# Counting edges with 32 columns of ones instead of 64 in a two-layer graph network

### What is the reference?

```python
# x: (6250, 256); src, dst: 206250 edges sorted by dst; edge_attr_64: (206250, 64), all float32
def _L0_gnn_ref(node_features, edge_index, edge_features, W1, b1, W2, b2):
    tgt = edge_index[1]
    agg = jax.ops.segment_sum(edge_features, tgt, num_segments=N_NODES)
    counts = jax.ops.segment_sum(jnp.ones((edge_features.shape[0],)), tgt, num_segments=N_NODES)
    agg = agg / jnp.maximum(counts, 1.0)[:, None]
    combined = jnp.concatenate([agg, node_features], axis=1)
    h = jax.nn.relu(combined @ W1 + b1)          # 320 -> 512
    return h @ W2 + b2                           # 512 -> 256

h = jnp.maximum(_layernorm(x), 0.0)
x = x + _L0_gnn_ref(h, edge_index, edge_attr_64, ...)
h = jnp.maximum(_layernorm(x), 0.0)
x = x + _L1_gnn_ref(h, src, dst, ...)            # mean of h over the sources of each node's edges
```

### Which lines change?

The block of ones has `CW` = 32 columns instead of 64, so a group's counts are 32 equal rows in PSUM and in `acc` instead of 64. Where all 64 partitions of inverse counts are needed, `inverse` clamps the 32 rows twice, once into each half of `deg`.

```diff
+    CW = 32
...
-        ones_top = ones[:, :].bitcast(BF16).rearrange("p (n d) -> p n d", d=2)[:, 0:FE, 1]
+        ones_top = ones[:, :].bitcast(BF16).rearrange("p (n d) -> p n d", d=2)[:, 0:CW, 1]
...
-                            ins = pe.matmul(bank[g % PARTS][lo:lo + FE, 0:WIN], ones_top, oneh_top[:, g % PARTS, c0 + c, :],
+                            ins = pe.matmul(bank[g % PARTS][lo:lo + CW, 0:WIN], ones_top, oneh_top[:, g % PARTS, c0 + c, :],
                                             start=(c0 + c == 0), stop=(c0 + c == CH - 1))
...
                 v = deg[:, half * P:(half + 1) * P]
-                dve.tensor_scalar(v, acc[FE:P, bass.ds((2 * i + q) * NM + half * P, P)], 1.0, None, ALU.max)
+                for r in range(0, FE, CW):
+                    dve.tensor_scalar(v[r:r + CW, :], acc[FE:FE + CW, bass.ds((2 * i + q) * NM + half * P, P)], 1.0, None,
+                                      ALU.max)
                 dve.drain()
                 dve.reciprocal(v, v)
...
                     if q % 2 == 0:
-                        add_window(acc[:, :], start, sums).then_inc(s_added[q], 1)
+                        add_window(acc[0:FE + CW, :], start, sums[0:FE + CW, :]).then_inc(s_added[q], 1)
                     else:
                         add_window(acc[0:FE, :], start, sums[FE:P, :])
-                        add_window(acc[FE:P, :], start, sums[0:FE, :]).then_inc(s_added[q], 1)
+                        add_window(acc[FE:FE + CW, :], start, sums[0:CW, :]).then_inc(s_added[q], 1)
```

More of the change, by code:

```diff
@@ L949, in edge_sums @@
                     pe.matmul(into[0:FE, 0:WIN], edg[:, q, c, :], oneh[:, k, c, :], start=(c == 0), stop=(c == CH - 1))
-                    ins = pe.matmul(into[FE:P, 0:WIN], ones_top, oneh_top[:, k, c, :], start=(c == 0),
+                    ins = pe.matmul(into[FE:FE + CW, 0:WIN], ones_top, oneh_top[:, k, c, :], start=(c == 0),
                                     stop=(c == CH - 1))
@@ L1574, in any_group @@
                         dve.wait_ge(a_sum, g * NW + w + 1)
-                        add_window(acc[:, :], w * WIN, bank[0][:, 0:WIN])
+                        add_window(acc[0:FE + CW, :], w * WIN, bank[0][0:FE + CW, 0:WIN])
                         dve.drain()
```

### What did one profiled run look like?

One profiled execution on the slowest core, in us unless ns is written; L12 is line 12 of the kernel. 1 busy time (PEld: TensorE's weight loads), 2 busy tenths in 40 slices (PEclk: granted clock), 3 DMA queues, 4 the chain that ended last, 5 costly groups with the idle time before them and its releaser, 6 DMA issues.

```text
span 1184.1 us, 29759 instructions
## 1 busy us (share of the span) xinstructions
PE 1110.3 (94%) x11455; PEld 805.4 (68%) x11455; DVE 794.4 (67%) x1853; ACT 500.2 (42%) x965; POOL 491.8 (42%) x464
## 2 busy tenths in 40 slices
PE   3799999999999996999999998999999999989998
PEld 2677777777777774667676774667576667746665
DVE  6867888887856677767666664666666666746662
ACT  5445645333114555444444443444344444424441
POOL 3111111110004660665665645566556657365600
PEclk9879999999999997999999998999999999989999
DMA  8766655555552220323232322223222323122300
GB/s 261 217 194 203 196 160 161 160 160 164 173 187 65 62 65 30 88 85 90 81 90 77 90 60 80 81 86 90 71 87 82 88 80 90 59 82 84 86 14 18
DMA packets 70826, 127.13 MB, mean 107 GB/s; under 512 B 11798, under 2 KB 31978, under 8 KB 70700
## 3 DMA queue, kind: packets, MB, share of 16 engines
q1 hardware_dynamic: 51820, 75.25, 20.7%
q0 software_dynamic: 18880, 50.20, 14.7%
HBM read 112.46 MB, written 12.95 MB: 106 GB/s over the span
## 4 chain that ended last, share of the span: by engine, by line
PE 85%; DVE 5%; ACT 3%; another core or an unknown queue 2%; DVEq 2%; issue 2%; DMA 1%; ACTq 0%; SPq 0%
PE bank L1208 33%; PE couples L1201 10%; PE couples L1031 9%; PE bank L1227 7%; PE bank L976 7%; PE bank L988 6%; PE bank L970 2%; PE bank L1239 2%; PE bank L1219 2%; PE couples L1036 2%; PE couples L941 1%; ACT areg L839 1%; PE couples L976 1%; DVE oreg L1639 1%
## 5 line engine op out<-in xcount | busy, mean ns | idle before, releaser
L621 POOL DMA_INDIRECT wide<-h_table,aggn x360 | 396.1, 1100 | 287.6 <-PE couples L1201 173.5
L1208 PE MATMUL bank<-hreg,areg 128*128 128x512 f16 x1911 | 473.1, 385 | 1.0 <-issue 1.0
L839 ACT ACTIVATE areg<-couples 128x784 bf16<-128x784 f32 x312 | 256.5, 824 | 392.0 <-PE couples L1201 343.1
L1208 PEld LDWEIGHTS bank<-hreg,areg 128*128 128x128 bf16 x1911 | 246.8, 144 | 102.1 <-issue 7.3
L1639 DVE TENSOR_TENSOR hids<-iota,kreg 128x1024 bf16<-128x1024 f16 (+1 forms) x312 | 182.3, 626 | 134.5 <-PE couples L1201 121.7
L1639 DVE TENSOR_TENSOR oreg<-iota,kreg 128x1024 bf16<-128x1024 f16 (+1 forms) x312 | 182.1, 625 | 54.8 <-PE couples L1201 36.2
L1031 PEld LDWEIGHTS couples<-oreg,kreg 128*64 128x64 f32 x3232 | 121.4, 146 | 63.8 <-issue 62.0
L1031 PE MATMUL couples<-oreg,kreg 128*64 128x48 f32 x3232 | 143.2, 234 | 19.7 <-DVE oreg L1388 14.6
L589 POOL TENSOR_TENSOR xr<-xr,b2bc 128x512 f32 x25 | 33.4, 1337 | 224.3 <-ACT h0buf L711 224.3
L1388 DVE TENSOR_TENSOR oreg<-iota,wide 128x384 f32<-128x384 f32 x202 | 122.3, 606 | 4.4 <-issue 1.3
L1201 PEld LDWEIGHTS couples<-oreg 128*128 128x128 bf16 x1248 | 68.8, 99 | 56.8 <-issue 15.1
(11 more groups left out here) (171 smaller groups left out, 1049.2 us busy)
## 6 DMA issues: line engine op xcount, KB each, us to landing
kreg<-in_edge_attr_dram SPq DMA_DIRECT2D x202, 256.0 KB, 2.7
h_table<-hreg SPq DMA_DIRECT2D x25, 256.0 KB
xr<-in_x_dram SPq DMA_DIRECT2D x6, 1024.0 KB, 7.7
wide<-h_table,aggn POOLq DMA_INDIRECT x360
out_dram<-hbuf SPq DMA_DIRECT2D x39, 128.0 KB
out_dram<-h0buf SPq DMA_DIRECT2D x9, 128.0 KB
wide<-in_L_gnn_W_dram SPq DMA_DIRECT2D x2, 512.0 KB, 8.8
hreg<-in_dst_dram SPq DMA_DIRECT2D x1, 512.0 KB
```

The source lines that it names most:

```text
L621: pool.indirect_dma_start(near[:, n % RING, w, :], None, table, bass.IndirectOffsetOnAxis(ap=nearsrc[:, k:k + 1], axis=0)).then_inc(s_rows ...
L839: act.activation(step.rearrange("p (a k) -> p a k", a=2), cpl[s % 2][:, :, 0:BC * KEYS], ACT.Copy).then_inc(s_adj, 1)
L1208: ins = pe.matmul(bank[4 + par], adj[:, par, :, h], htab[:, h, :], start=(h == 0), stop=(h == TN - 1))
```

### How fast was the old version?

| what | value |
|---|---|
| time, median of 3 runs | 1181.82 us |
| the profiled execution's own time | 1185.94 us |
| its span | 1184.1 us |
| mean granted TensorE clock | 0.975 |
| TensorE matmul busy | 1110.3 us (94%) |
| VectorE busy | 794.4 us (67%) |
| TensorE busy, 200 to 250 us | 49.55 of 50 us |
| VectorE busy, 200 to 250 us | 40.01 of 50 us |

### Faster or slower?

New time over old: 1.0178, so slower.

The changed kernel takes 1203.11 us (median of 9 runs, 1198.46 to 1210.53) against 1182.62 us for the kernel before (median of 10). The ratio is 1.0178, 95% interval 1.0152 to 1.0203: 1.8% slower, about 21 us, and outside the predicted range. The profiled execution took 1207.3 us, with a span of 1205.4 us.

The account below looks back on a forecast made before the run. The prediction took TensorE to bound the edge stage. From 1181.8 us it took off 5 us for cheaper counting products and added 1.8 us for extra clamps: 1178.6, stated as 1179 us, range 1169 to 1187 us.

Parts of the forecast that it names:

- the bound of the edge stage: Edge stage, to about 345 us: TensorE is nearly always busy and most waits end on it.
- each counting product 5 ns cheaper: Eight counting products in each of 202 groups: shorter weight loads save 8 us at most, 5 us likely.
- this case: Counting products on TensorE: no gain if issue or the 48 streamed columns set the pace.
- Only the weight load shrinks: Counting products on TensorE: the streamed operand keeps its 48 columns; the load record falls 24 ns, estimated 5 ns per product.
- the 93 ns of a 32-column load: A load already in the kernel, 93 ns against 117 for 64 columns, used to size the counting products' saving.
- The added clamps: 32 inverse-count steps on VectorE: 7 us added, mostly in slack; about one clamp in each of eight spans costs 1.8 us.
- The strongest way to a slower kernel: Edge stage: TensorE gains nothing, two clamps a span add 3.5 us, 1185 us; chance of slower by over 0.3% 0.21.

### Why was the prediction wrong?

The main cause: with 32 columns of ones beside features of 64 columns, TensorE changes the width of its products twice in every group, and each change holds up the first load of the new width by about 0.1 us. It is shown in four ways: the narrow products alone took 1204.9 us (ratio 1.0184), the whole loss; 48 columns of ones lost nothing (ratio 0.9985, 0.9966 to 1.0004); with features of 32 columns too, the gap ahead of the counting loads was 0.03 us instead of 0.19; and two more changes of width in each group cost about 51 us more (ratio 1.0618), while the same reordering with 64 columns stayed at 1.0021.

The loss comes in two parts. About 15 us come in the later 161 of the 202 groups of edges, at the higher clock in both kernels, and the hold-ups account for them. About 9 us come in the first 41 groups, to 91 us, where TensorE was also at its lower clock until 86 us. In the traces that lower stretch lasts to 70, 86 and 116 us in the three kernels with changes between 64 and 32 columns, while the five without them first reach the higher level at 26 to 27 us. So the late clock comes with the changes of width; no run varies it alone, and why it comes is not shown.

- The forecast took TensorE for the bound of the edge stage. From about 80 us on that was right (busy 49.55 of 50 us from 200 to 250 us), and what a group costs there reaches the end: the copy of the counts, behind the last group, starts 22.6 us later and the rest of the kernel is unchanged. From 20 to 82 us it was not: TensorE was busy for 46.5 of 62 us, and 12 us of its idle time were waits for VectorE's one-hots.
- The forecast made each counting product 5 ns cheaper, 8 us at most, 5 us likely. The loads do start 10 ns apart instead of 15. But from the first counting product to the next 128-column product it is 0.21 us in both kernels, and with 48 columns 0.20 us (203.74 to 203.94), so at most some 0.01 us a group, 2 us in all, can be claimed for the narrower loads. The 48-column kernel, which has the narrower loads and no hold-ups, was no faster beyond its interval. The forecast had named this case (nothing if issue or the 48 streamed columns set the pace), but gave it the smaller part.
- "Only the weight load shrinks" is the step that failed. The forecast counted the load's length and took the overlap with the neighbours as given. Before, the first counting load starts 0.05 us behind the last feature load; after the change 0.19 us behind it. Behind the counting products, a following group starts after 0.21 us instead of 0.14 to 0.16, although the loads between are shorter. A following 128-column product starts after 0.21 us instead of 0.26: a change of width was there already, so nothing is added. Together a group costs 0.09 us more ahead of a 128-column product and about 0.20 us more ahead of a group, 25 us in all; some 9 us of waits for one-hots went away, as a slower TensorE asks for them later, and what is left of the 22.6 us by which the stage ends later falls in the early stretch at the lower clock.
- The forecast read the 93 ns of a 32-column load that the kernel already had. That was a good guide to the length (93 ns by the median) and none to the start, for it says nothing of a 64-column product in front.
- The Trainium skill, TensorEngine Tiling (Array Packing), section Key Properties, says that changing the tiling mode, not just the tile, drains TensorE. The traces agree, at 0.14 us later for the first load into 32 columns and about 0.1 us on the way back. The same page of the Trainium skill, When to Use Tiling, ties 64 columns to the division of the array in two and 32 to that in four; the run with 48 columns fits if 48 take the division in two. That the hold-up is a wait for products in flight is the Trainium skill's account: the records show when loads start, not what the array does in between.
- The added clamps were given 1.8 us. With the clamps alone doubled the kernel took 1185.9 us, ratio 1.0022 (1.0006 to 1.0039), about 2.6 us: the right size. In the changed kernel they add nothing that can be told, 1.0178 with them and 1.0184 without, since TensorE has become slower and VectorE has more slack.
- The strongest way to a slower kernel that the forecast saw (load width does not matter, two clamps in each span of 24 groups on the path, 1185 us) had its first half nearly right, but not the loss: that the products' width could matter to their neighbours was missing from it.

### What carries over to other kernels?

Count the changes of column width in the stream of products before narrowing one kind of them: between 64 and 32 columns each cost about 0.1 us here, more than eight narrower products save. Going from 64 to 48 columns cost nothing and gained nothing that shows. If a narrow kind is wanted, have all neighbours at the same width; the run with 32 columns throughout had no gap, but left out half of the features, so what a complete kernel would take is not measured. In a timeline of weight loads read the time from the last load of one kind to the first of the next, and check it on the products, since loads run ahead of them. And where a view prints a granted clock of 1.00 near the start, compare the length of one product with a later stretch before believing it.

### What did the runs show of the hardware that was not expected?

- The length of a load falls with its columns, but its place in the stream sets the time: bfloat16 loads of 64, 48 and 32 columns have median records of 112, 103 and 93 ns, float32 loads of 64 and 32 columns 138 and 110 ns.
- Switching between float32 and bfloat16 products costs nothing that shows, as long as the width stays: with four switches in a group instead of two the ratio was 1.0021 (0.9995 to 1.0046).
- In the kernels whose products change between 64 and 32 columns TensorE stayed at its lower clock for longer, though it was busy for 62.67 of 71 us in the first 41 groups and the kernel before only for 46.53 of 62 us. The price of the level is seen in a group ahead of a group: 1.30 us at the lower one (70.03 to 71.33) and 0.81 at the higher in the changed kernel, 1.07 (68.26 to 69.33) and about 0.61 in the kernel before.
